# Last MoE stage moved into the recurrent block, causal mask of the transposed scores moved to GpSimd

### What does this kernel compute?

```python
scores = jnp.einsum('bhqd,bhkd->bhqk', Q, K) / jnp.sqrt(jnp.float32(dk))      # L0 attention, 16 heads, dk = 8
scores = jnp.where(causal, scores, NEG)
m = jnp.max(scores, axis=-1, keepdims=True)
e = jnp.exp(scores - m)
attn = e / jnp.sum(e, axis=-1, keepdims=True)
out = jnp.einsum('bhqk,bhkd->bhqd', attn, V)
...
# L1, after the RWKV block
x = x + ga * _L1_attn_ref(h, ...)
h = _layernorm(x, axis=-1) * (1 + cb) + sb
x = x + gb * _L1_ffn_ref(h, ...)

def _L1_ffn_ref(x, gate_w, w1, w2, w3):                                       # E = 8 experts, H = 64, top 2
    scores = jax.nn.softmax(xf @ gate_w, axis=-1)
    top_scores, top_idx = jax.lax.top_k(scores, 2)
    scale = jnp.zeros((T, E)).at[jnp.arange(T)[:, None], top_idx].set(top_scores)
    xs = scale.T[:, :, None] * xf[None, :, :]
    h = jax.nn.silu(jnp.einsum('etd,edh->eth', xs, w1)) * jnp.einsum('etd,edh->eth', xs, w3)
    return jnp.einsum('eth,ehd->etd', h, w2).sum(axis=0).reshape(B, S, D)
```

### What does the change do?

(1) Attention: `mask_kq` and its matmuls are gone. GpSimd writes 0 into the upper triangle of the exponentials after ScalarE has written them, and the PV matmuls wait for that (`masked`). (2) `stage_last` is gone. Its weights, router and expert slots are in `stage_rwkv`'s own block: logits, softmax and top 2 of chunks 0 and 1 stand in `body(8)`; norm and router of chunks 2 and 3 stand between the first expert slots. The slots' intermediates have four buffers instead of two, laid over tiles of the recurrence, and in a slot VectorE does the product of the slot before ahead of the scaling of the up matmul.

```diff
@@ stage_core, gpsimd
+                def mask(g, u):
+                    pool.wait_ge(prob_done, NU * g + u + 1)
+                    pool.affine_select(out=pt[:, u % 4, :, 0:P], in_=pt[:, u % 4, :, 0:P], compare_op=ALU.is_ge, fill=0.0,
+                                       base=0, pattern=[[0, 2], [1, P]], channel_multiplier=-1).then_inc(masked, 1)
...
-                for g in range(2, NG):
-                    pool.wait_ge(pv_done, NQ * (g - 1))
-                    keep_v(g % 2, g)
+                for g in range(NG):
+                    for u in range(NU):
+                        c, j, _ = UNITS[u]
+                        if j >= 4 * c:
+                            mask(g, u)
+                        if u == 7 and 1 <= g < LAST:
+                            pool.wait_ge(pv_done, NQ * g)
+                            keep_v((g + 1) % 2, g + 1)
@@ stage_core, tensor: scores, outputs
-                        if diagonal:
-                            mm = pe.matmul(out[:, 0:P], G.identb[:, :], G.mask_kq[:, :], start=False, stop=True,
-                                           skip_group_check=True)
...
+                    if j >= 4 * c:
+                        pe.wait_ge(masked, 16 * g + 8 * c + 2 * (j - 4 * c) + 2)
@@ stage_rwkv, tiles
+        cs, gs, us, sg, hid = ([t[:, chunk(k)] for t in pair for k in range(2)]
+                               for pair in ((e1b, num), (e2b, den), (e1, n2), (e2, aa), (gap, bb)))
@@ stage_rwkv, tensor: body, last_experts
+                    if u == UNITS:
+                        logits(0)
+                        logits(1)
                     keys(u, 1)
...
+                    if u == UNITS:
+                        turn_chosen(0)
+                        turn_chosen(1)
                     down(p, 1, 3)
...
+                def last_experts():
+                    pe.wait_ge(expand_done, 3)
+                    factors(0)
+                    expert_gate(0)
+                    expert_up(0)
+                    last_centre(2)
+                    factors(1)
+                    last_centre(3)
+                    expert_gate(1)
+                    expert_up(1)
+                    factors(2)
+                    last_variance(2)
+                    last_variance(3)
+                    expert_gate(2)
+                    expert_up(2)
+                    factors(3)
+                    logits(2)
+                    expert_gate(3)
+                    expert_up(3)
+                    factors(4)
+                    logits(3)
+                    expert_down(0)
...
+                    for n in range(6, NN):
+                        expert_gate(n)
+                        expert_down(n - 2)
+                        expert_up(n)
+                        if n == 7:
+                            turn_chosen(2)
+                        if n == 9:
+                            turn_chosen(3)
+                        if n + 1 < NN:
+                            factors(n + 1)
+                        if n == 11:
+                            turn_out(0)
...
@@ stage_rwkv, scalar: last_experts
+                    keep_factors(0)
+                    last_square(2)
+                    keep_factors(1)
+                    last_square(3)
+                    keep_factors(2)
+                    last_rstd(2)
+                    last_rstd(3)
+                    keep_factors(3)
+                    silu(0)
+                    silu(1)
+                    keep_factors(4)
+                    silu(2)
+                    silu(3)
+                    load_act_set(nc, act, EXP_LN_SET)
+                    exponentials(1)
+                    keep_factors(5)
...
@@ stage_rwkv, vector: body, last_experts
+                    else:
+                        route_shift(0)
+                        route_weights(0)
+                        route_top(0)
+                        route_parts(0)
...
+                def last_experts():
+                    gated(LAST, 0)
+                    dve.wait_ge(r_new, 2 * UNITS + 1)
+                    add_rwkv(dve, G, 2)
+                    gated(LAST, 1)
+                    dve.wait_ge(r_new, 2 * UNITS + 2)
+                    add_rwkv(dve, G, 3)
+                    scale_gate(0)
+                    scale_up(0)
+                    scale_gate(1)
+                    scale_up(1)
+                    last_modulate(2)
+                    scale_gate(2)
+                    last_modulate(3)
+                    scale_up(2)
+                    join(0)
+                    scale_gate(3)
+                    join(1)
+                    scale_up(3)
+                    route_shift(1)
+                    join(2)
+                    scale_gate(4)
+                    route_weights(1)
+                    scale_up(4)
+                    join(3)
+                    scale_gate(5)
+                    route_top(1)
+                    scale_up(5)
+                    join(4)
+                    for n in range(6, NN):
+                        scale_gate(n)
+                        join(n - 1)
+                        if n in (7, 10, 14):
+                            add_experts((n - 6) // 4)
+                        scale_up(n)
+                        if n == 6:
+                            route_parts(1)
+                    join(NN - 1)
+                    add_experts(NC - 1)
@@ build
-        stage_rwkv(nc, G, A)
-        stage_last(nc, G, A, out)
+        stage_rwkv(nc, G, A, out)
```

More of the change, by code:

```diff
@@ L1391, in _, with stage_rwkv @@
                 enter_ln0(dve, G, n0 + 2 + c, c, G.r_done)
-def stage_rwkv(nc, G, A):
+def stage_rwkv(nc, G, A, out):
     mem = G.mem
@@ L1439, in stage_rwkv, with ln_last @@
         n0 = G.ln_count
-        G.ln_count += 8 * LAYERS + 4
         banks = G.psum3
+        w1, w3 = m.sb("w1", [P, E, 64]), m.sb("w3", [P, E, 64])
+        w2 = m.sb("w2", [P, PAIRS, P])
+        logit = m.sb("logit", [P, NT, E])
+        wide, wide_out = m.sb("wide2", [P, NT, 14]), m.sb("wide2_out", [P, NT, 14])
+        best, pick = m.sb("best2", [P, NT, 8]), m.sb("pick2", [P, NT, 8])
+        total = m.sb("total2", [P, NT, 1])
+        chosen = m.sb("chosen2", [P, NT, E])
+        chosen_rest = m.sb("chosen2_rest", [P, 2, NT, E])
+        chosen_part = m.sb("chosen2_part", [P, NT, 3, E], BF16)
+        chosen_t = m.sb("chosen2_t", [3 * E, NC, CH], BF16)
+        expand = m.sb("expand", [3 * E, PAIRS, 2, 64], BF16)
+        cs, gs, us, sg, hid = ([t[:, chunk(k)] for t in pair for k in range(2)]
+                               for pair in ((e1b, num), (e2b, den), (e1, n2), (e2, aa), (gap, bb)))
+        o_tok = [t[:, k * CH:(k + 1) * CH].rearrange("p (t m) -> p t m", t=4) for t in (k_s, v_s) for k in range(2)]
+        w_in = mem.sem("l_w_in")
+        logit_psum, logit_kept, step, shifted, exp_done = (
+            mem.sem(n) for n in ("l_logit", "l_logit_kept", "l_step", "l_shifted", "l_exp"))
+        comb_done = mem.sem("l_comb")
+        expand_zero, expand_done = mem.sem("l_expand_zero"), mem.sem("l_expand")
+        chosen_turned, chosen_kept = mem.sem("l_chosen_turned"), mem.sem("l_chosen_kept")
+        c_psum, g_psum, u_psum, y_psum = mem.sem("l_c"), mem.sem("l_g"), mem.sem("l_u"), mem.sem("l_y")
+        cs_done, gs_done, us_done, silu_done, hid_done = (mem.sem(n) for n in ("l_cs_d", "l_gs_d", "l_us_d", "l_silu_d", "l_hid_d"))
+        x_fin, out_psum, o_kept, o_out = mem.sem("l_x_fin"), mem.sem("l_o"), mem.sem("l_o_kept"), mem.sem("l_o_out")
+        gb = G.mod[:, 1, 5, :]
+        c_bank, y_bank, o_bank, g_bank, u_bank = G.bank[0:2], G.bank[2:4], G.bank[4:6], G.bank[6], G.bank[7]
+        logit_bank, var_bank = G.bank[4], G.bank[2:4]
+        chosen_bank = (G.bank[0], G.bank[1], G.bank[4], G.bank[5])
+        out_d = out.rearrange("b (t p) c -> p (b t) c", p=P)
+        def ln_last(c):
+            return n0 + 4 * UNITS + (2, 3, 6, 7)[c]
         def seq(b, q):
@@ L1481, in _ @@
                     load_channel_weights(sp, G, A, l + 1)
+                for dst, name in ((w1, "w1"), (w3, "w3")):
+                    sp.dma_start(dst[:, :, :], A["L1_ffn_" + name].rearrange("e d h -> d e h")).then_inc(w_in, 16)
+                sp.dma_start(w2[:, :, :], A["L1_ffn_w2"].rearrange("(p e) h d -> (e h) p d", e=2)).then_inc(w_in, 16)
+                for c in range(NC):
+                    sp.wait_ge(o_kept, c + 1)
+                    sp.dma_start(out_d[:, 4 * c:4 * c + 4, :], o_tok[c]).then_inc(o_out, 16)
+                sp.wait_ge(o_out, 16 * NC)
+            @block.gpsimd
+            def _(pool):
+                pool.memset(expand[:, :, :, :], 0.0).then_inc(expand_zero, 1)
+                pool.wait_ge(expand_zero, 1)
+                for a in range(3):
+                    pool.affine_select(out=expand[:, :, :, :], in_=expand[:, :, :, :], compare_op=ALU.not_equal, fill=1.0,
+                                       base=-E * a, pattern=[[-2, PAIRS], [-1, 2], [0, 64]], channel_multiplier=1)\
+                        .then_inc(expand_done, 1)
```

(161 more changed lines are left out.)

296 lines of the change are left out of this document (63 added, 233 removed).

### Where does the old version spend its time?

One profiled execution on the slowest core, in us unless ns is written; L12 is line 12 of the kernel. 1 busy time (PEld: TensorE's weight loads), 2 busy tenths in 40 slices (PEclk: granted clock), 3 DMA queues, 4 the chain that ended last, 5 costly groups with the idle time before them and its releaser, 6 DMA issues. The chain is left out here.

```text
span 1141.8 us, 12815 instructions
## 1 busy us (share of the span) xinstructions
PE 1049.3 (92%) x4046; PEld 461.4 (40%) x4046; DVE 767.4 (67%) x1311; ACT 579.4 (51%) x904; POOL 12.1 (1%) x26
## 2 busy tenths in 40 slices
PE   6779999999888999999999999659999999988698
PEld 3433444444333344444444443224343443433332
DVE  4868888888455755555555555478888988894565
ACT  3324666666664322222222222468778787877233
POOL 1000000000000000000000000000000000000000
PEclk9868999999989999999999999989999999999799
DMA  2721222200021364455455451000000000000100
GB/s 80 230 63 29 53 52 53 53 25 11 13 67 47 73 142 110 108 131 114 104 131 119 104 126 48 29 0 23 8 22 10 0 22 0 1 0 1 28 10 28
DMA packets 49980, 64.69 MB, mean 57 GB/s; under 512 B 17570, under 2 KB 41232, under 8 KB 45328
## 3 DMA queue, kind: packets, MB, share of 16 engines
q1 hardware_dynamic: 49100, 63.28, 23.5%
q10 hardware_dynamic: 832, 0.79, 0.2%
HBM read 55.87 MB, written 5.77 MB: 54 GB/s over the span
## 5 line engine op out<-in xcount | busy, mean ns | idle before, releaser
L1098 DVE TENSOR_REDUCE part_max<-psum 128x1 f32<-128x512 f32 (+3 forms) x304 | 187.7, 659 | 46.3 <-PE psum L709 26.5
L945 ACT ACTIVATE pt<-psum 128x1024 f32<-128x1024 f32 (+1 forms) x192 | 150.9, 813 | 133.2 <-PE psum L729 96.4
L1257 DVE TENSOR_TENSOR moe_gu<-moe_silu,psum 128x512 f32<-128x512 f32 x132 | 90.8, 688 | 152.0 <-PE psum L861 147.2
L1082 ACT ACTIVATE moe_silu<-psum 128x512 f32<-128x512 f32 x112 | 66.9, 597 | 200.1 <-PE psum L856 200.1
L856 PE MATMUL psum<-h,moe_wt 128*128 128x512 f32 x264 | 135.7, 596 | 1.6 <-ACT moe_silu L1050 1.6
L861 PE MATMUL psum<-h,moe_wt 128*128 128x512 f32 x264 | 135.2, 593 | 0.5 <-DVE moe_gu L1257 0.5
L866 PE MATMUL psum<-moe_hid,moe_wt 128*128 128x512 f32 x264 | 135.0, 593 | 0.7 <-DVE moe_hid L1265 0.7
L705 PE MATMUL psum<-ka,qa 72*128 72x512 bf16 (+3 forms) x384 | 119.0, 353 | 4.7 <-DMA ka<-rows_k 2.8
L726 PE MATMUL psum<-qa,ka 75*128 75x512 bf16 (+3 forms) x384 | 106.0, 339 | 5.1 <-DMA qa<-neg_t 4.8
L1265 DVE TENSOR_TENSOR moe_hid<-moe_gu,qa 128x512 f32<-128x512 f32 x120 | 83.1, 693 | 13.7 <-DVE moe_gu L1257 5.8
L743 PE MATMUL psum<-pt,va_g 128*32 128x512 f32 (+3 forms) x768 | 85.3, 517 | 0.4 <-ACT pt L945 0.4
(11 more groups left out here) (247 smaller groups left out, 1383.3 us busy)
## 6 DMA issues: line engine op xcount, KB each, us to landing
qa<-comb_rows SPq DMA_DIRECT2D x56, 512.0 KB, 6.2
qa<-rows_q SPq DMA_DIRECT2D x21, 192.0 KB
ka<-rows_k SPq DMA_DIRECT2D x21, 192.0 KB
o_den<-acc SPq DMA_DIRECT2D x32, 64.0 KB, 2.2
moe_raw<-in_L_ffn_eg_w SPq DMA_DIRECT2D x32, 64.0 KB, 5.5
moe_raw<-in_L_ffn_eu_w SPq DMA_DIRECT2D x32, 64.0 KB, 5.3
moe_raw<-in_L_ffn_ed_w SPq DMA_DIRECT2D x32, 64.0 KB, 5.0
qa<-comb_rows SPq DMA_DIRECT2D x16, 128.0 KB, 3.1
```

Source lines behind the costliest of these rows:

```text
L945: act.activation(pt[:, u % 4, :, 0:n], score_bank[u % 2][:, :, 0:n], ACT.Exp, scale=SCALE)\
L1082: act.activation(sg[:, c % 2, :], g_bank[:, :], ACT.Silu).then_inc(silu_done, 1)
L1098: dve.tensor_reduce(part_max[:, h0:h0 + heads, slot], bank_of("fill", f)[:, 0:heads * nk].rearrange("p (h n) -> p h n", h=heads), AX_X, AL ...
L1257: dve.tensor_tensor(gu[:, at % 2, :], sg[:, at % 2, :], u_bank[:, :], ALU.mult).then_inc(gu_done, 1)
```

### What were the times without the change?

| | |
|---|---|
| time, median of 3 runs | 1147.82 us (1147.4 to 1154.81) |
| profiled execution: its own time, its span | 1143.54 us, 1141.8 us |
| busy over the span | PE 1049.3 (92%), DVE 767.4 (67%), ACT 579.4 (51%), POOL 12.1 (1%) |
| attention, 150 to 200 us: busy of 50 us | PE 50.00, DVE 40.74, ACT 32.34, POOL 0.65; clock 1.00 |
| 1050 to 1075 us: busy of 25 us | PE 16.77, DVE 11.96, ACT 10.22; clock 0.83 |
| 1075 to 1095 us: busy of 20 us | PE 17.05, DVE 10.60, ACT 8.32; clock 0.79 |
| 1095 to 1142 us: busy of 47 us | PE 41.13, DVE 26.41, ACT 14.91; clock 1.00 |
| matmuls with `mask_kq` (L729) | 256, 52.5 us busy, 224 ns each |

### What did the forecast say?

TensorE was taken to bound both changed stretches, until VectorE's row maxima limit attention. From 1147.8 us, 10 us for attention and 18 us for the end were subtracted, giving 1120 us, range 1110 to 1129.

### Did it help?

Faster: a run takes 2.5% less time than it did.

| | before | after |
|---|---|---|
| time, median of 10 runs each | 1147.61 us (1141.72 to 1162.0) | 1118.83 us (1113.48 to 1130.35) |
| ratio after/before, 95% interval | | 0.9749 (0.9703 to 0.9795) |
| profiled execution: its own time, its span | 1143.54, 1141.8 us | 1115.47, 1113.5 us |

The account below looks back on a forecast made before the run.

Parts of the forecast that it names:

- 10 us from attention: Attention: dropping 256 mask matmuls saves 9 to 10 us of at most 14 us; 10 us in the sum.
- 18 us from the end: Between last recurrent unit and expert slots: 22 us earlier start, less 2 to 3 us and 1 us, leaves 18 us.
- The price of a mask: Attention on TensorE: each mask matmul costs 0.055 us, the 0.22 us shown being latency; 256 give at most 14 us.
- VectorE's maxima as the limit: Attention, narrow diagonal units: VectorE's row maxima limit the gain to 9 to 10 us of at most 14.
- GpSimd's select off the path: Attention: selects cost 0.3 to 0.75 us per unit, covered because PV matmuls read exponentials about 1.5 us later.
- The way to a slower kernel: Attention: selects over 1.2 us queue up, hold PV matmuls 30 us in all; then 1150 us; chance of slower 0.02.
- The head start of 22 us at the fourth slot: End: the fourth expert slot's gate matmul starts near 1068 instead of 1089.78, 22 us earlier.
- What the router gives back, 2 to 3 us: Slots four to seven: half the router, 4.5 us on VectorE, and two more table loads give back 2 to 3 us.
- logits, 1 us: End: logits beside the last recurrent unit's matmuls cost 1 us.
- The later slots' pace: Twelve later expert slots: they keep near 3.4 us each, perhaps less with four buffers.

### Why was the prediction right, and where its reasons were not?

It said 1120 us (1110 to 1129), 10 us from attention and 18 us from the end. Measured: 1118.83 us, ratio 0.9749 (0.9703 to 0.9795), and in the profiled executions 10.3 us and 18.0 us. The end's 18 us repeat to 0.1 us; of attention's 10.3 us some is the clock of the two executions, and at similar clocks the mask change was worth 9.4 us.

**The main cause** is the end. The norm and router of the last stage ran between the last recurrent unit and the first expert slot, with TensorE mostly idle and its clock at half; now they run beside matmuls. From the last unit's first gated product to the end the kernel took 85.7 us and takes 67.8 us, and it takes 67.8 us as well with the mask matmuls put back, and 85.7 us with the mask change alone.

**The price of a mask, right.** It was read from the distance of two starts, 0.055 us, not from the 0.22 us shown for one. With every mask matmul issued twice, a group of heads with 32 more of them took 31.99 us instead of 30.23: 0.055 us each.

**VectorE's maxima as the limit, wrong but for a small part.** The prediction took 4 to 5 us off the 14 because VectorE couldn't follow in the narrow units. Of the eight groups of heads, 0 to 7, the groups 1 to 6 could have gained 6 x 1.76 = 10.6 us and gained 8.1. In a steady group 1.57 of the 1.76 us arrived, with VectorE busy 24.45 of 28.70 us; of the missing 0.19 us, 0.13 came back when GpSimd's selects were left out, so at most 0.06 us is left for VectorE's maxima by themselves. The other groups lack more: group 1 lacks 0.44 us; group 3 lacks 0.74 us, with TensorE waiting 0.38 us for the transfer of the row maxima; group 6 lacks 0.69 us, with TensorE idle for 2.1 us instead of 1.4, one wait for VectorE's negated maxima having grown from 0.4 to 0.8 us. The last group has no fills and TensorE has gaps: twice the masks left it at 44.32 us against 44.33, and at similar clocks the mask change gave 0.1 us there. The size was right, and for the most part for a wrong reason. That the traces show 10.3 us is luck besides: the stretch up to the end of the first group got 3.7 us shorter, of which 0.6 to 0.8 us at similar clocks, and the last group ran 1.5 us longer at a lower clock.

**GpSimd's select off the path, right but for the last group.** A select took 0.41 us, inside the stated 0.3 to 0.75 us. Leaving all of them out, and the wait for them, moved the kernel from 1118.83 to 1118.32 us and a group from 28.66 to 28.53 us. TensorE waited for a select once, for 0.8 us in the last group. (The Trainium skill, "GPSIMD Engine Reference", section 3.1, gives 1.03 cycles an element for the shortest loop bodies, in cycles of 1.2 GHz; by it the 256 elements alone would be an estimated 0.22 us. The 0.41 us measured is more, and the section prices no dispatch on GpSimd.) The way to a slower kernel, selects of over 1.2 us that queue up, didn't open.

**The head start of 22 us at the fourth slot, slightly too large.** It was 20.0 us: that gate matmul came 13.65 us behind the gated product instead of 33.62. TensorE held norm matmuls of chunks 2 and 3 ahead of the slots' own, and the chain ran through the Ln and Exp of chunk 2 and its modulation on VectorE, behind which the third gate's scaling stood. The second gated product also came 2.46 us behind the first instead of 1.72, behind the router's transposes.

**What the router gives back, 2 to 3 us, and logits, 1 us: the first too small, the second too large.** By the ninth slot the head start was down to 16.4 us, so the slots gave back 3.6 us, although they were faster slots; the logits beside the last unit's matmuls cost 0.25 us (31.94 us instead of 31.69 from the batch's residual add to the gated product).

**The later slots' pace, "near 3.4 us, perhaps less with four buffers", mis-sized, and the reason wrong.** They take 3.09 us. In the kernel before, with two buffers, moving the product of the slot before ahead of the scaling of the up matmul gave 3.09 us too, and 2.9 us in all. The down matmul had waited for that product, which released the load of its weights 0.84 us after the load before. In the changed kernel the slots behind the ninth gained 1.5 us by their pace. So the measured sum is 20.0 - 3.6 + 1.5 = 18.0, where the prediction had 22 - 3 - 1: the errors cancel, and 18 us came out by that.

**A term that the prediction didn't have: the clock.** From 1066 to 1082 us, in the hole, the granted clock was 0.53 and 0.50, which is the lower level of 1.2 GHz. TensorE had stood for 2.65 us (1057.70 to 1060.35) and worked for about 6 us before it fell; with the new slot order alone it was at 0.50 from 1059 to 1061 us already, back at 1.00 from 1062 to 1068 us, and at 0.50 again by 1069, so the same idle time doesn't fix when it falls. The first slot began at it: its gate matmul took 2.08 us instead of 1.12. Seven extra matmuls in the old hole, otherwise useless, shortened the same stretch by 2.5 us, all of it in the transposes and the first slot. The 18 us were read between rows at both speeds and so held this without naming it.

By the single changes, then, the 17.9 us of the end are 2.9 us of order and 15.0 us of hidden norm and router, with about 2.5 us of clock inside the latter. That the parts add up this way within the changed kernel wasn't run; behind its ninth slot only 1.5 us of the 2.9 can be seen.

What stays open: the stretch up to the end of the first group varied from 114.83 to 118.72 us over four profiled executions of kernels with the same code there. The shortest of them, at the clock of the changed kernel's execution (0.67 and 0.68 from 60 to 70 us), is 0.8 us longer than the 114.05 us of the changed kernel, so most of the 3.7 us is clock; why the clock differs there isn't known. The last group took 45.84 us in the changed kernel's execution, at a clock of 0.81, and 43.57 us in the kernel with the mask change alone, at 0.88.

### What carries over to other kernels?

Price a small matmul by the distance to the next start, and count it only in stretches where its engine has no gap; the same instruction is worth 0.055 us in one group and at most 0.02 us in another. A stage border with a serial chain behind it costs the chain, and here also the clock of what follows it; VectorE, with 1.3 us to spare in each slot of 3.4, took the norm and router of two chunks for 3.6 us of the head start. Compare executions by the distance between two instructions that both kernels have, and look at the granted clock in that stretch before giving the difference to the change. Before adding buffers to a loop, look at which product the waiting matmul needs and whether the engine makes it in that order.

### What did the runs show that was not expected?

Useless work made a stretch shorter. With seven extra matmuls, 6.48 us of TensorE for five of them, the stretch to the end fell from 85.7 to 83.25 us; one run of the whole can't show that in a kernel whose runs spread over 20 us. In the kernel before, the clock was 1.00 up to 1066 us and 0.53 in the next 8 us, though TensorE had been busy 5.65 of the 8 us before.

Two parts timed alone gave ratios of 0.9849 and 0.9743, whose product is 0.9596, and together 0.9749 (0.9703 to 0.9795). The stretches of the traces show no overlap of the two gains: groups 1 to 6 and the stretch from the last unit to the end, which agree to 0.1 us between kernels with the same code there but for single waits and one group at a lower clock, are shorter by the same amounts alone and together, to 0.6 us. What differs from one execution to the next is the first 120 us, the last group (43.7 to 44.3 us with the same code) and single stretches of the middle, by up to 3 us, at different granted clocks.
